# One block for the middle and expert stages, and a new order inside a tick

**Profile.** How to read it: one execution, slowest core, us unless ns; L and a number is a source line. 1 busy time by engine, 2 the same in 40 slices (tenths; PEclk the granted TensorE clock), 3 DMA queues, 4 the chain that set the end, 5 groups by cost and what they waited for, 6 DMA issues and landing times. The chain is left out here.

```text
span 1280.4 us, 24412 instructions
## 1 busy us (share of the span) xinstructions
PE 1185.0 (93%) x7917; PEld 1067.1 (83%) x7917; DVE 918.9 (72%) x1652; ACT 833.4 (65%) x1465; POOL 383.6 (30%) x413
## 2 busy tenths in 40 slices
PE   7999999999999999999888999937799999999993
PEld 6989999999999999998667777735689889888983
DVE  2477778777777777776647777763688888888882
ACT  2377877878777887877645445513477777767672
POOL 2000000000000000000022455453066686676675
PEclk9999999999999999999989999957899999999997
DMA  4598999999989966565110111122465576576543
GB/s 169 178 270 245 247 248 244 252 239 252 249 243 246 244 207 188 180 196 150 49 50 5 47 50 49 42 89 72 157 158 158 135 171 169 148 173 160 152 114 35
DMA packets 103989, 205.77 MB, mean 161 GB/s; under 512 B 18665, under 2 KB 45553, under 8 KB 103922
## 3 DMA queue, kind: packets, MB, share of 16 engines
q1 hardware_dynamic: 81010, 166.78, 43.2%
q0 software_dynamic: 22912, 38.17, 15.1%
HBM read 164.93 MB, written 42.12 MB: 162 GB/s over the span
## 5 line engine op out<-in xcount | busy, mean ns | idle before, releaser
L493 DVE TENSOR_TENSOR n_lo<-n_raw,n_hi 112x1024 fp32r<-112x1024 f32 x128 | 156.2, 1220 | 14.9 <-ACT n_hi L368 14.7
L631 PE MATMUL ps_m<-v_hi,w_hi 128*128 128x256 f32 x512 | 150.4, 294 | 4.6 <-DVE w_lo L498 4.6
L498 DVE TENSOR_TENSOR w_lo<-ps_v,w_hi 128x512 fp32r<-128x512 f32 x128 | 87.7, 685 | 89.3 <-ACT w_hi L380 89.3
L1475 POOL DMA_DIRECT2D r_xs<-a_bias_row x40 | 24.5, 612 | 411.1 <-PE ps_s L598 411.1
L631 PE MATMUL ps_m<-v_lo,w_hi 128*128 128x256 f32 x512 | 145.1, 283 | 0.0
L631 PE MATMUL ps_m<-v_hi,w_lo 128*128 128x256 f32 x512 | 145.1, 283 | 0.0
L598 PE MATMUL ps_s<-halves,g_hi 128*128 128x404 f32 x512 | 141.5, 357 | 0.2 <-DVE halves L488 0.2
L1814 POOL DMA_INDIRECT out<-e_y,e_token x64 | 116.9, 1827 | 80.0 <-ACT e_y L1867 60.4
L368 ACT ACTIVATE n_hi<-n_raw 112x1024 fp32r<-112x1024 f32 x128 | 135.1, 1055 | 1.1 <-DMA n_raw<-ctxN 1.1
L1888 ACT ACTIVATE stage<-e_ps_u,e_gub 128x512 f32<-128x512 f32 (+1 forms) x96 | 59.3, 618 | 113.9 <-PE e_ps_u L2029 71.0
L488 DVE TENSOR_TENSOR halves<-stage,halves 128x1616 fp32r<-128x1616 f32 x64 | 117.8, 1840 | 14.7 <-ACT halves L361 14.7
(11 more groups left out here) (282 smaller groups left out, 3383.1 us busy)
## 6 DMA issues: line engine op xcount, KB each, us to landing
stage<-ctxT SPq DMA_DIRECT2D x64, 808.0 KB, 7.0
n_raw<-ctxN SPq DMA_DIRECT2D x64, 448.0 KB, 5.9
n_raw<-ctxN SPq DMA_DIRECT2D x64, 384.0 KB, 7.1
e_gu_raw<-gu SPq DMA_DIRECT2D x48, 512.0 KB
r_xs<-a_bias_row POOLq DMA_DIRECT2D x40, 514.0 KB, 4.7
e_dn_raw<-dn SPq DMA_DIRECT2D x24, 512.0 KB, 3.6
e_x_raw<-r_xs SPq DMA_DIRECT2D x16, 514.0 KB, 5.0
rows<-ws_w SPq DMA_DIRECT2D x4, 1024.0 KB, 7.0
```

The costliest lines, as they stand in the source:

```text
L493: dve.tensor_tensor(n_lo[b][:, :, :], n_raw[c % 2][:, :, b, :], n_hi[b][:, :, :].bitcast(F32), ALU.subtract).then_inc(n_lo_done, 1)
L498: dve.tensor_tensor(w_lo[c % 2][:, :, :, b, :].rearrange("p h k q -> p k h q"), ps_v[b][:, :].rearrange("p (k h q) -> p k h q", k=CT, h=2) ...
L631: mm = pe.matmul(ps_m[:, 0:D], x[:, h, k, :, :], y[:, ft, :], start=c == 0 and h == 0 and k == 0 and i == 0, stop=c == CH - 1 and h == 1 a ...
```

**Timings so far.**

- time, median of 3 runs: 1282.7 us (1277.51 to 1285.39)
- the profiled execution: its time, its span: 1282.15 us, 1280.4 us
- granted TensorE clock, mean: 0.969
- busy: TensorE, VectorE, ScalarE, GpSimd: 93%, 72%, 65%, 30%
- add of a result onto out (L1814), 64 of them: 1827 ns each on GpSimd
- chain that ended last, its largest parts: TensorE 23%, VectorE 3%, issue 2%, DMA 2%

**Task.**

```python
def _layernorm(x, axis=-1, eps=1e-05): ...

def _L0_ffn_ref(hidden_states, router_weight, ...):        # 8 experts, 4 per token
    x = hidden_states.reshape(-1, D)                        # 2048 tokens x 256
    logits = x @ router_weight.T + router_bias
    topk_logits, topk_idx = jax.lax.top_k(logits, TOP_K)
    topk_w = jax.nn.softmax(topk_logits, axis=-1)
    combine = zeros.at[arange(N)[:, None], topk_idx].set(topk_w)
    gate_up = jnp.einsum('nd,ejd->nej', x, gate_up_proj) + gate_up_proj_bias
    gate, up = jnp.split(gate_up, 2, axis=-1)
    gate = jnp.minimum(gate, SWIGLU_LIMIT)
    up = jnp.clip(up, -SWIGLU_LIMIT, SWIGLU_LIMIT)
    act = (up + 1.0) * gate * jax.nn.sigmoid(SWIGLU_ALPHA * gate)
    out = jnp.einsum('nei,edi->ned', act, down_proj) + down_proj_bias
    return jnp.einsum('ned,ne->nd', out, combine)

# x: (32, 64, 256); ctx_1024: (32, 1601, 256)
x = x + _L0_xattn_ref(ctx_1024, _layernorm(x), ...)   # first stage
x = x + _L0_attn_ref(_layernorm(x), ...)              # middle stage: q, k1, k2, v1, v2, mix, norm, Wo
x = x + _L0_ffn_ref(_layernorm(x), ...)               # expert stage
```

**Modification.** The middle and the expert stage are emitted into one block, so that no engine waits for the others between them; this block and that of the first stage are made with no_gpsimd_drain, and the first stage's GpSimd code ends with a wait for its last memset. Within a tick TensorE does the logit and the position, and VectorE the logit copy, the address and the subtraction for the rank, ahead of the output product and its norm. In the expert stage the store of the rows to out, and its wait for the bias, stand behind the loads of unit 2's rows and of its first weight half. The adds of a unit onto out wait for each half of it separately. GpSimd's expert code starts with a wait for the combined weights, and ScalarE evicts the older unit's second half before it splits the down weights.

```diff
@@ -249,7 +249,7 @@
         pt_ready = sem("pt_ready")
         pt_hi_done = sem("pt_hi_done")
         pt_lo_done = sem("pt_lo_done")
-        block = ctx.enter_context(nc.Block())
+        block = ctx.enter_context(nc.Block(no_gpsimd_drain=True))
 
         WCH = 4
         WF = WIN * D // WCH
@@ -835,7 +835,7 @@
 TOP = 4
 
 
-def latent_attention(nc, io, rows, mean, rstd, ident, weights, norms, routing, experts_weights):
+def latent_attention(nc, block, io, rows, mean, rstd, ident, weights, norms, routing, experts_weights):
 
 
 
@@ -1228,8 +1227,8 @@
             ticks(dve, [(3, stats_mixed), (5, rank_beats), (4, routed), (5, rank_count), (1, transposed),
                         (5, rank_mask), (3, norm_mixed), (5, rank_total), (5, rank_slots), (2, squares(0)),
                         (3, turned), (1, projected(0)), (4, split_pieces(dve, experts_weights.gate_up_low)),
-                        (2, squares(1)), (0, last_norm), (3, norm_out), (4, logit), (5, address),
-                        (4, rank_sub), (1, projected(1))], lambda t, p: None)
+                        (2, squares(1)), (0, last_norm), (4, logit), (5, address),
+                        (4, rank_sub), (3, norm_out), (1, projected(1))], lambda t, p: None)
             routing.shift(dve)
             routing.make_units(dve, ps_sq[0])
             routing.weigh(dve)
@@ -1374,7 +1373,7 @@
                     norms.pe_sum(pe, PAIRS - 1, 1, norm_bank)
 
             ticks(pe, [(4, routed), (1, transposed), (2, squares), (3, turned), (1, projected(0)),
-                       (3, output), (1, queries), (4, logit), (5, position), (1, projected(1)),
+                       (4, logit), (5, position), (3, output), (1, queries), (1, projected(1)),
                        (0, last_norm), (2, mix)], last_norm_end)
             pe.matmul(ps_sq[0][:, 0:E], routing.every[:, :], routing.count[:, NTILE, :], start=True, stop=True)\
               .then_inc(routing.totalled, 1)
@@ -1475,6 +1474,7 @@
             pool.dma_start(dst.rearrange("(c p r) d -> p c (r d)", p=64, r=4), src).then_inc(self.cleared, 16)
         pool.wait_ge(self.cleared, 16 * self.CLEARS)
         pool.memset(lent, 0.0).then_inc(self.filled, 1)
+        pool.wait_ge(self.filled, 2)
 
     def scatter(self, pool, t):
         pool.wait_ge(self.kept, t + 1)
@@ -1672,7 +1672,7 @@
            .then_inc(self.dn_low, 1)
 
 
-def experts(nc, io, rows, routing, ident, weights, stage, halves, norms, out):
+def experts(nc, block, io, rows, routing, ident, weights, stage, halves, norms, out):
 
     ctx = ExitStack()
 
@@ -1786,13 +1785,14 @@
                 if there(u + 1):
                     load_bias(u + 1, 1 - p, expert)
                     weights.load_down(sp, u + 1, expert)
-                if isinstance(u, int) and u == 0:
-                    sp.wait_ge(biased, NTILE // 2)
-                    sp.dma_start(out.rearrange("(t b) s d -> (b s) t d", b=2), rows[:, :, :]).then_inc(out_stored, 16)
                 if there(u + 2):
                     load_x(u + 2, p, first_row)
                     for half in range(2):
                         weights.load_gate_up(sp, u + 2, half, expert)
+                        if u == 0 and half == 0:
+                            sp.wait_ge(biased, NTILE // 2)
+                            sp.dma_start(out.rearrange("(t b) s d -> (b s) t d", b=2), rows[:, :, :])\
+                              .then_inc(out_stored, 16)
 
             sp.wait_ge(routing.scattered, 16 * TOP * NTILE)
             load_x(0, 0, lambda u: 0)
@@ -1807,14 +1807,16 @@
             flat = out.rearrange("b s d -> (b s) d")
 
             def add(u):
-                pool.wait_ge(s["y"], 2 * (u + 1))
                 if u:
                     pool.wait_ge(added, additions(u))
                 for j in range(TILES[u]):
+                    if j % (TILES[u] // 2) == 0:
+                        pool.wait_ge(s["y"], 2 * u + 1 + j // (TILES[u] // 2))
                     pool.indirect_dma_start(flat, bass.IndirectOffsetOnAxis(ap=token[u % 4][:, j:j + 1], axis=0),
                                             y[u % 3][:, j, :], None, bounds_check=ROWS - 1, oob_is_err=False,
                                             compute_op=ALU.add).then_inc(added, 16)
 
+            pool.wait_ge(routing.combined, 1)
             pool.memset(offered[:, :, :], 0.0).then_inc(offered_zero, 1)
             pool.wait_ge(offered_zero, 1)
             pool.wait_ge(routing.tabled, routing.TABLED)
@@ -1895,9 +1897,9 @@
                         high(u - 1, 1 - p, NI - 1)
                     if it == 0:
                         need(act, "down", u, back=2, per=2)
-                        weights.down_high(act, u, p)
                         if there(u - 2):
                             evict(u - 2, p, 1)
+                        weights.down_high(act, u, p)
                     if it == 1 and there(u + 1):
                         gate_up_high(u + 1, 1 - p, 0)
                         x_high(u + 1, 1 - p, 0)
@@ -2082,8 +2084,9 @@
         cross_attention(nc, io, rows, mean, rstd, ident, stage, halves, attention_weights, norms, routing)
         routing.place(nc, outer)
         weights = ExpertWeights(nc, outer, io)
-        latent_attention(nc, io, rows, mean, rstd, ident, attention_weights, norms, routing, weights)
-        experts(nc, io, rows, routing, ident, weights, stage, halves, norms, out)
+        with nc.Block(no_gpsimd_drain=True) as block:
+            latent_attention(nc, block, io, rows, mean, rstd, ident, attention_weights, norms, routing, weights)
+            experts(nc, block, io, rows, routing, ident, weights, stage, halves, norms, out)
 
 
 def lay_out(inputs):
```

**Forecast.** TensorE was taken to bound the kernel except in three gaps: block boundary, unit 2's rows and tail. With the ticks' cost, 1282.7 - 4.5 - 9.5 - 1 + 1 = 1268.7, say 1268.5 us, between 1261 and 1276.

**After the run.** The kernel now needs 1.5% less time.

| | before | changed |
|---|---|---|
| median, us | 1283.89 (4 runs, 1277.51 to 1285.39) | 1262.89 (4 runs, 1262.29 to 1263.67) |
| profiled execution: span, mean granted clock | 1280.4, 0.969 | 1260.6, 0.978 |
| TensorE busy, us | 1185.0 | 1181.2 |

The ratio is 0.9846, with a 95% interval of 0.9811 to 0.9881: the kernel became 1.5% faster, by about 20 us. TensorE's work is the same, 7917 instructions in both; what went is time in which it stood still or ran slowly. To find where, one lays marks into both timelines that both kernels have, and compares the stretches between them. The marks: the first GpSimd instruction of the middle stage (644 us), the last scatter's issue (861 us), the first gate product of unit 0, the transposes of the rows of units 3 and 23, the last add onto out, and the end.

What follows compares the result with a forecast made beforehand.

Steps and rivals of the forecast that it cites:

- the tail: End of the expert stage: the last unit's first add starts during the second eviction, minus 1 us.
- The store moved behind unit 2's loads: Expert stage: unit 2's rows, loaded ahead of the 2 MB store, land before unit 1 needs it, minus 9.5 us.
- The boundary of the blocks: Middle to expert stage: first sorted-row load waits for scatters, not for drain and meeting of engines, minus 4.5 us.
- The ticks: Middle stage: logit and position only change places, so order wins little; later output, norm and last tile, plus 1 us.
- the later norm of the last tile: End of the middle stage: last tile, whose scatters end the stage, comes up to 1 us later, plus 1 us.
- the first boundary: Between the first and the middle stage: a gain of under 1 us.
- The strongest way to the other side: Later norm delays 16 ticks by 1 us each, store delays unit 2's weights: 1286 us; chance of slower 0.04.

**Why the prediction was right, and which of its terms were off.**

The main cause of the gain is the load of unit 2's rows, which the kernel before issued behind a 2 MB store and the wait in front of it: with only that order put back the kernel took 1275.04 us, 12 us of the 21 us lost again.

The prediction was 1268.5 us in a range of 1261 to 1276, with 0.58 for faster by over 1%. Measured were 1262.89 us against 1283.89, 1.5% faster. Direction and range held; the gain was under-sized, 14.2 us from a time before of 1282.7 against 21 us between the medians and 19.8 between the profiles. The largest error is the tail, for which it put 1 us and which brought 6.8.

**The store moved behind unit 2's loads: right, a little small.** The prediction said that unit 2's rows queue behind the bias and the 2 MB store, and that loading them first ends the stall: 8.6 us of waiting and 1.9 us of slow clock, less 1 us for a second weight half that now shares the DMA engines with the store, 9.5 us in all. The stretch from unit 0's first gate product to unit 3's transposes lost 11.25 us, from 52.40 to 41.15. With the store alone put back it took 52.70 us, and TensorE again stood still for 8.08 us. So this one move is over half of the result. Of the 11.25 us, 8.11 are idle time and 2.35 are unit 2's own work, which from its transposes to those of unit 3 took 18.33 us behind the stall and 15.98 without it: that is the low clock, for which 1.9 us had been put. Another 0.60 us lie in unit 0, from its first gate product to unit 1's transposes, which took 5.20 us before and 4.60 changed, but 5.25 both with the store put back and with only the order in a tick put back, so the store is not needed to explain it. The second weight half cost nothing, as TensorE was busy in all 15 of the 15 us from 900 us on while store and weights shared the DMA engines. What the prediction did not part is the wait from the transfer: by the estimate from the trace, 3.3 us of the idle came from SyncE standing at the store's wait for the bias, and 4.8 us from a load that took 8.59 us beside the store instead of 3.8.

**The boundary of the blocks: the amount nearly right, the division wrong.** The prediction took 4.5 us off, with an estimated 3 us for the scatters to land and the rest for "the drain and the meeting of all engines"; its own figures, 7.3 less 3, give 4.3. The stretch from the last scatter's issue to the first gate product became 3.61 us shorter: the load leaves 2.75 us sooner behind that issue (5.47 us, before 8.22), and it lands 0.85 us faster (3.35 us, before 4.20), for which no run shows a reason. The landing takes longer than the 3 us, 4.5 us from the end of the issue at 862.30 us to the load at 866.80. And the meeting of the engines costs nothing: with two blocks but no drain the stretch took 12.38 us against 12.29 in one block. With two blocks and the drain it took 16.13 us (15.90 before). So the drain by itself, the step with which a block ends on GpSimd, accounts for the gain here; once it was off, the shared block, the part that the change is named after, added nothing measurable. A shared block that keeps the drain at its end would have none at this boundary either; that was not run. The transposes of the combined weights do run ahead, as predicted, at 861.00 us; they did not shorten the chain, as with two blocks and no drain they began at 864.69 us and the stretch was as long.

**The tail: the step that failed.** The prediction gave the tail 1 us, for a first add of the last unit that starts during its second eviction. It was 6.8 us: 4.0 us up to the last add and 2.8 us behind it. The last unit's adds do not wait for its evictions at all. In the kernel before the last eviction began at 1261.59 us, and the first add of that unit 10 us later:

```profile
1261.59 0.47 ACT L1867 ACTIVATE space<-e_ps_d,e_share 128x256 f32<-128x256 f32 x1 [0.94 <-PE e_ps_d L2004]
...
1271.93 1.54 POOL L1814 DMA_INDIRECT out<-space,e_token  x1 [2.85 <-DMA out<-e_y,e_token]
```

The ten adds of the last three units (21, 22 and 23) are one chain on GpSimd: each unit waits for the landing of the one before it, and the first add of unit 21 leads it. The chain of the kernel before shows it (start, us, what):

```profile
1267.55 3.56 DMA out<-e_y,e_token
...
1271.93 1.54 POOL out L1814
1273.47 0.30 issue
1273.78 1.54 POOL out L1814
```

And the first and the last add of the chain in the changed kernel:

```profile
1234.23 1.61 POOL L1815 DMA_INDIRECT out<-e_y,e_token  x1 [6.27 <-ACT e_y L1869]
...
1256.81 1.54 POOL L1815 DMA_INDIRECT out<-space,e_token  x1 [0.30 <-issue]
```

From the first add of unit 21 to the last of all it takes 22.62 us before and 22.58 after (22.36 to 22.93 in the other kernels): a chain of nearly fixed length, which simply begins sooner. With the adds waiting for both halves of a unit again, and nothing else undone, the stretch up to the last add took 2.81 us more. The rest of the 4.0 us fits the weight split that no longer stands ahead of the second eviction, from two traces and not from a run. The 2.8 us behind the last add are, but for 0.3 us, GpSimd's drain at the end of the program, which the prediction had not counted though the diff takes it away: with the drain put back, the distance from last add to end was 6.65 us, against 4.11 without it.

**The ticks: plus 1 us forecast, nothing found.** The middle stage took 217.39 us before and 216.27 us changed, 217.02 us with the old order put back alone, and between 215.65 and 217.98 us in kernels with the new one. That order could win little where TensorE is 93% busy held; the later norm of the last tile, which was to cost 1 us, does not show above the spread either. The gain of under 1 us at the first boundary does not show: the first stage took 643.88 us before and 644.09 to 647.67 us in the seven kernels without the drain there.

**Not foreseen: the long run of the units became slower,** by 1.84 us between unit 3 and unit 23. Neither the split of the adds (304.49 us without it, against 303.28 with it and 301.44 before) nor the order of eviction and weight split (303.15 us with the old one) explains it, nor any other part that was undone alone (303.04 to 303.40 us). VectorE's clip of the up half grew from 402 to 437 ns in the mean at the same time, as twelve clips now begin in the midst of one of GpSimd's adds. Whether that is the cause is open, and the 301.44 us are from one profile.

The strongest way to the other side, 1286 us by later norms in 16 ticks and weights delayed by the store, did not happen in either part. Its two prices do not give its time either: 16 us in place of the 1 us and another 8.6 us make 1292 us.

**What to carry to other kernels.**

A large store in the queue ahead of the next unit's small load costs three times: the load stands behind whatever the store waits for, it shares the DMA engines with the store, and the clock of the starved engine falls. Put the load that feeds the busiest engine first, even where the store could be asked for at the same time. A block boundary that follows a scatter should be priced in three parts, the landing (here 5.4 us from the last issue to the load), the drain (10.0 us) and the meeting of the engines (1.9 us), since the largest one hides the others. And when a kernel ends in a chain of dependent DMAs, look for the first link: what starts the chain sooner moves the end by as much.

**What the runs showed of the hardware.**

The drain of GpSimd is not free behind outstanding indirect DMAs. In the kernels without it the load of the sorted rows leaves 5.0 to 5.7 us behind the last scatter's issue, with it 8.2 us (before) and 9.95 us (two blocks, drained). In the latter nothing moved on the DMA engines from 870 to 875 us (share 0.00), so the drain outlasts the transfers. At the end of the program it costs 2.54 us. The meeting of the engines itself took under 2 us from the last issue (1.93 us).

The clip on VectorE, which reads and writes SBUF only, lasted 0.42 us mostly, and 0.69 to 0.72 us in the changed kernel where it began 0.57 to 0.63 us into one of GpSimd's indirect adds. The Trainium skill, page "SBUF — State Buffer", section "SBUF: two separate sides", says that VectorE in its two-port mode and GpSimd lock a shared pair of ports against each other, for a whole instruction. The trace agrees in part. The clip at 1205.25 us took 0.71 us while GpSimd worked on the DMA that it had begun at 1204.62, but it was done at 1205.96, before the 1.61 us of that instruction were over; and in the kernel before one at 1222.18 us took 0.42 us while a DMA begun at 1222.02 was under way. So not the whole of an indirect DMA instruction slows the clip, and a clip that begins 0.12 to 0.36 us into one goes unhindered.
